# Attention stage of a transformer layer: a new order of its steps, and normalising, rope and value products done elsewhere

## The chip, the cores and the metric

The kernel runs on one core of one Trainium2 chip. The metric is the device time of one execution in microseconds (us). The core has a tensor engine (PE; its weight loads are listed as PEld), a vector engine (DVE), a scalar engine (ACT), a general engine (GpSimd, POOL in the profile) and SyncE (SP), which here only issues DMAs. Each engine works through its own program in order and waits on semaphores that the others raise.

## The reference

`x` is [4, 1024, 512] float32: 4 batches of 1024 tokens. The layer is attention with a residual, then a mixture-of-experts feed-forward part with a residual. Only the attention part changes. Cut to what matters:

```python
xn = _layernorm(x)
q = _rmsnorm((xn @ wq).reshape(b, s, H, DK), q_norm_w)      # H = 16 heads, DK = 128
latent = xn @ w_kv_down                                     # 128 wide
v = latent @ wv
k = concat(rope(latent @ w_k_rope), latent @ w_k_nope)      # 64 + 64 wide per head
k = _rmsnorm(k, k_norm_w)                                   # q is rope'd in its first 64 too
scores = (q @ k.T) / sqrt(128), causal mask
out = softmax(scores) @ v
x2 = x + out @ wo
```

The value and output weights of each head are multiplied together ahead of time, so that the kernel multiplies the probabilities with the shared 128-wide latent and the result with one [128, 512] matrix per head.

## The kernel before

The program has stages: weight preparation, attention, routing of the tokens, the experts. The attention stage is the function `attention`. It loops over 4 batches and, in each, over 8 rounds; a round handles a pair of heads. Every float32 product is made of three matmuls on split operands (`mm3`: high by high, high by low, low by high), so each operand needs a high part (an ACT copy with rounding) and a low part (a DVE subtraction).

A batch starts with its layer norm: 8 tiles of 128 tokens are normalised (DVE), turned (PE, L636), split (ACT, DVE), and the latent is made from them (L643 to L648). Nothing of the attention rounds runs in that stretch. Then a round has two kinds of step, listed by `plan`:

- "head" steps, one per tile of 128 tokens: PE projects q and k of the two heads into one PSUM bank (15 matmuls of 256 columns); ACT takes sums of squares (L439); GpSimd adds an epsilon (L397) and raises to -1/2 (L402); DVE scales k, applies rope to q and k, and multiplies q by its norm weights (L535 to L558); PE turns the four [128, 128] blocks (L706); ACT and DVE split them into `qkT_hi` and `qkT_lo`. The norm weight of k is put in here as `k_scale`.
- "softmax" steps `u`, 16 per round: the scores of query tile `t` and head `h` against keys up to `t` (so 128 to 1024 columns); DVE takes the row maximum (L578) and turns it into a shift with q's `rstd` (L581); ACT exponentiates with that `rstd` as its scale (L462); DVE takes the reciprocal of the row sum (L590) and multiplies the probabilities by it (L592); PE turns them block by block (L753); ACT and DVE split them (L410, L491). Query tiles go from the first to the last, two tiles of one head, then the same two of the other. After each such group PE makes the value product of one head (up to 256 columns wide), it is split into `oT_hi` and `oT_lo`, and `out_ps` collects both heads' outputs of a tile, which DVE adds to `acc` (L615), once per tile.

The heads of the next round are projected after the last of the 16 softmax steps has begun (`with_next and u >= STEPS` in `plan`), seven of the eight before the round ends. The turned blocks of all kinds go through a ring of two PSUM banks, `turn`, which `turn_free` guards: a use waits until the low part of the use before the last one is made. The scores and projections share another PSUM area, `slot`.

## Time and profile before

| | us |
|---|---|
| Median of 3 runs | 4169.23 (4166.03 to 4186.42) |
| The profiled execution, its own time | 4173.68 |
| Its span, first to last instruction | 4171.7 |
| Start of attention's first load to issue of its last store | 97.97 to 2808.56 |
| Stages after attention, from their first load | 2816.34 to the end |

Times within a profile are microseconds from the start of the span. "Busy" is the time in which an engine had an instruction in flight; the granted clock is TensorE's, as a share of 2.4 GHz. In a list of groups, "L753 PE MATMUL out<-in x2304 | 371.7, 289" is line 753, engine, operation, the names written and read, the count, the summed busy time and the mean ns of one.

### The profile page before, as it was taken

To read this page: it belongs to the slowest core of one execution; us is meant where nothing else is said; L and a number is where in the kernel's file an instruction comes from. 1 tells how busy PE (TensorE), PEld (TensorE's weight loads), DVE (VectorE), ACT (ScalarE), POOL (GpSimd) and SP (SyncE) were. 2 spreads that over 40 slices of the span, in tenths; PEclk is the share of its full clock that TensorE was granted. 3 is DMA by queue.
4 is the path that set the end of the run, shared out by engine and by line. 5 is a ranking of instruction groups with operands and counts; after the bars stand their busy time and mean duration, and the time that the engine had idled before them with its cause. 6 is when DMAs were issued, how large, how long until landed. Compare 5 with 4: busy or idle time off the path is not lost. (4 is left out here: it accounts for less than half of the span.)

```text
span 4171.7 us, 73966 instructions
## 1 busy us (share of the span) xinstructions
PE 3518.2 (84%) x21028; PEld 2984.5 (72%) x21029; DVE 2684.5 (64%) x6751; ACT 1814.9 (44%) x5403; POOL 1155.6 (28%) x1291
## 2 busy tenths in 40 slices
PE   2798988789889879889878898985997699999997
PEld 1687887678878768778767887874775577676776
DVE  3677877678778777787767777864654344343343
ACT  3455555455555445555545555542332233333332
POOL 1111011010110011101110011002443577777773
PEclk6899999889999989999988999997998899999999
DMA  7101001110010110100111001003231566666664
GB/s 291 51 23 45 23 23 53 44 36 23 23 45 23 39 49 23 45 23 23 53 44 36 23 23 45 23 31 107 61 81 41 144 157 167 154 152 155 155 137 71
DMA packets 91771, 288.09 MB, mean 69 GB/s; under 512 B 13761, under 2 KB 14146, under 8 KB 86274
## 3 DMA queue, kind: packets, MB, share of 16 engines
q1 hardware_dynamic: 47010, 183.52, 12.8%
q0 software_dynamic: 44640, 103.18, 11.8%
q8 instruction: 49, 0.80, 0.1%
q14 instruction: 72, 0.59, 0.1%
HBM read 199.23 MB, written 87.43 MB: 69 GB/s over the span
## 5 line engine op out<-in xcount | busy, mean ns | idle before, releaser
L397 POOL TENSOR_TENSOR at_sums_eps<-at_sums,at_att_eps 128x4 f32<-128x4 f32 x256 | 53.5, 209 | 2066.7 <-ACT at_squares L439 2066.7
L462 ACT ACTIVATE at_probs<-at_slot,at_shift,at_rstd 128x128 f32<-128x128 f32 (+7 forms) x512 | 426.3, 833 | 280.6 <-DVE at_shift L581 274.3
L410 ACT ACTIVATE at_pT_hi<-at_turn 128x512 fp32r<-128x512 f32 (+3 forms) x768 | 350.4, 493 | 420.1 <-PE at_turn L753 418.2
L753 PE MATMUL at_turn<-at_ident,at_probs 128*128 128x128 f32 x2304 | 371.7, 289 | 160.8 <-DVE at_probs L592 154.6
L439 ACT ACTIVATE at_squares<-at_slot 128x128 f32<-128x128 f32 x1024 | 268.9, 277 | 487.8 <-PE at_slot L45 487.8
L491 DVE TENSOR_TENSOR at_pT_lo<-at_turn,at_pT_hi 128x512 fp32r<-128x512 f32 (+3 forms) x768 | 401.9, 551 | 54.9 <-ACT at_pT_hi L410 50.1
L753 PEld LDWEIGHTS at_turn<-at_ident,at_probs 128*128 128x128 f32 x2304 | 258.2, 145 | 189.8 <-issue 166.0
L578 DVE TENSOR_REDUCE at_row_max<-at_slot 128x1 f32<-128x128 f32 (+7 forms) x512 | 383.9, 750 | 10.2 <-PE at_slot L685 10.0
L43 PE MATMUL at_pv<-at_pT_hi,at_lat_hi 128*128 128x256 f32 (+1 forms) x1280 | 369.6, 289 | 3.5 <-DVE at_oT_lo L491 3.4
L44 PE MATMUL at_pv<-at_pT_lo,at_lat_hi 128*128 128x256 f32 (+1 forms) x1280 | 364.0, 284 | 0.0
L45 PE MATMUL at_pv<-at_pT_hi,at_lat_lo 128*128 128x256 f32 (+1 forms) x1280 | 362.6, 283 | 0.0
L43 PE MATMUL at_slot<-at_wqk_hi,at_xT_hi 128*128 128x256 f32 x1024 | 305.1, 298 | 60.2 <-ACT at_probs L462 53.8
L43 PE MATMUL at_slot<-at_qkT_hi 128*128 128x512 f32 (+3 forms) x768 | 317.4, 413 | 0.0
L45 PE MATMUL at_slot<-at_wqk_hi,at_xT_lo 128*128 128x256 f32 x1024 | 293.5, 287 | 0.0
L44 PE MATMUL at_slot<-at_wqk_lo,at_xT_hi 128*128 128x256 f32 x1024 | 293.0, 286 | 0.0
L44 PE MATMUL at_slot<-at_qkT_lo,at_qkT_hi 128*128 128x512 f32 (+3 forms) x768 | 284.0, 370 | 0.0
L45 PE MATMUL at_slot<-at_qkT_hi,at_qkT_lo 128*128 128x512 f32 (+3 forms) x768 | 281.1, 366 | 0.0
L592 DVE TENSOR_SCALAR at_probs<-at_probs,at_row_inv 128x128 f32<-128x128 f32 (+7 forms) x512 | 266.4, 520 | 18.2
L43 PE MATMUL ex_gate_up<-ex_w_hi,ex_rowsT_hi 128*128 x640 | 268.0, 419 | 8.6 <-DVE ex_rowsT_lo L1538 2.5
L558 DVE TENSOR_TENSOR at_qk<-at_slot,at_q_norm 128x256 f32<-128x256 f32 x256 | 107.9, 421 | 256.9 <-ACT at_squares L439 256.6
L1459 POOL DMA_INDIRECT out<-ex_y,ex_token x160 | 254.4, 1590 | 53.8 <-issue 43.1
L402 POOL TENSOR_TENSOR at_rstd<-at_sums_eps,at_minus_half 128x4 f32<-128x4 f32 x256 | 258.6, 1010 | 22.2
(269 smaller groups left out, 9834.1 us busy)
## 6 DMA issues: line engine op xcount, KB each, us to landing
ex_w_raw<-in_w SPq DMA_DIRECT2D x32, 1536.0 KB, 7.5
at_wqk_hi<-scratch_w_hi SPq DMA_DIRECT2D x32, 640.0 KB, 3.9
at_wqk_lo<-scratch_w_lo SPq DMA_DIRECT2D x32, 640.0 KB, 5.1
at_wvo_hi<-scratch_w_hi SPq DMA_DIRECT2D x32, 512.0 KB, 3.6
at_wvo_lo<-scratch_w_lo SPq DMA_DIRECT2D x32, 512.0 KB, 4.5
pw_raw<-in_attn_w SPq DMA_DIRECT2D x8, 1280.0 KB, 7.9
at_x_in<-in_x SPq DMA_DIRECT2D x4, 2048.0 KB, 10.5
scratch_x<-at_acc SPq DMA_DIRECT2D x4, 2048.0 KB, 8.9
```

The costliest lines, as they stand in the source:

```text
L43: pe.matmul(out, a, b, start=start, stop=False)
L44: pe.matmul(out, a, b_rest, start=False, stop=False)
L45: last = pe.matmul(out, a_rest, b, start=False, stop=stop)
L402: nc.gpsimd.tensor_tensor(rstd[:, i, :], sums_eps[:, i, :], minus_half[:, 0:4], ALU.pow).then_inc(rstd_ready, 1)
L410: nc.scalar.activation(dst, src, ACT.Copy, **more).then_inc(signal, 1)
L439: last = nc.scalar.activation(squares[:, k, :], banks("qk", u)[:, k * DK:(k + 1) * DK], ACT.Square, accum_out=sums[:, u, k:k + 1])
L462: nc.scalar.activation(probs[:, u % 3, 0:width], banks("scores", u)[:, 0:width], ACT.Exp, bias=shift[:, u % 2:u % 2 + 1], scale=rstd[:, t, ...
L491: nc.vector.tensor_tensor(dst, src, high, ALU.subtract).then_inc(signal, 1)
L578: nc.vector.tensor_reduce(row_max[:, one], banks("scores", u)[:, 0:width], AXIS_X, ALU.max).then_inc(max_ready, 1)
L592: nc.vector.tensor_scalar(probs[:, n % 3, 0:width], probs[:, n % 3, 0:width], row_inv[:, one], None, ALU.mult).then_inc(probs_ready, 1)
L753: last = nc.tensor.transpose(turn[:, w % 2, k - blocks[0], :], probs[:, (u - 2) % 3, k * P:(k + 1) * P], ident[:])
L1459: nc.gpsimd.indirect_dma_start(out_rows, bass.IndirectOffsetOnAxis(ap=token[:, n:n + 1], axis=0), y[:, n % YS, :], None, compute_op=ALU.ad ...
```

## The change

The function `attention` is written anew; the stages after it only get three semaphores from outside (`Moved`).

- Query tiles go from the last to the first, and the two heads of a tile follow each other (`tile_of`).
- The next round's projections and turns stand between the softmax steps of the current round, at steps fixed by two tables (`project_at`, `turn_qk_at`); the next batch's layer norm stands inside the last round of the current batch (`stats_at`, `late_project_at`).
- A value product covers two tiles of both heads: up to 512 columns wide, 4 products per round where there were 8. The value products, the outputs and the projections share a ring of two PSUM banks, `misc`.
- The probabilities aren't multiplied by the inverse row sum any more. Each head's output of a tile is multiplied by it as it is added to `acc`: two `scalar_tensor_tensor` per tile where there was one addition.
- DVE multiplies the projected q and k by `norm_rows` in one instruction; GpSimd then scales both by `rstd` and applies rope, with tables that contain k's norm weight. The maximum is negated as it is taken, and the exponential has no scale.
- The x2 store and the x load are cut into pieces; `acc` is loaded from x by DMA and no longer copied by ACT.

The core of the diff (the new plan, GpSimd's and DVE's work, and PE's order within a step):

```diff
+class Body:
+
+
+    def __init__(self, steps):
+        self.steps = steps
+        self.misc, self.turns = {}, {}
+        for step in steps:
+            for what, n, back in step:
+                if what in ("values", "project", "lat"):
+                    self.misc[what, n] = len(self.misc)
+                if what == "out":
+                    for h in range(2):
+                        self.misc[what, n, h] = len(self.misc)
+                if what in ("turn_qk", "turn_x", "turn_lat"):
+                    self.turns[what, n] = len(self.turns)
+                if what == "probs":
+                    for c in range(len(key_chunks(tile_of(n)))):
+                        self.turns[what, n, c] = len(self.turns)
+
+
+def tile_of(u):
+    return TB - 1 - u // 2
+
+
+def key_chunks(t):
+    half = (t + 2) // 2
+    return [range(0, t + 1)] if t < GT else [range(0, half), range(half, t + 1)]
+
+
+def probs_place(u):
+
+    return (u % 3, 0) if u < TB else ((u // 2 + 1) % 3, u % 2 * BANK)
+
+
+GROUP = 4
+STEPS = 2 * TB
+GROUPS = STEPS // GROUP
+X_STAGES = 3
+
+
+def attention_bodies():
+    values_at = {GROUP * n + GROUP + 2: n for n in range(GROUPS)}
+    outs_at = {8: [7], 9: [6], 12: [5], 13: [4], 15: [3, 2], 16 + 4: [1], 16 + 5: [0]}
+    project_at = {1: [0], 3: [1], 5: [2], 7: [3], 9: [4], 10: [5], 11: [6], 12: [7]}
+    turn_qk_at = {4: [0], 6: [1], 8: [2], 10: [3], 12: [4], 13: [5], 14: [6], 15: [7]}
...
+    def body(after, heads, fresh, split):
+        steps = []
+        for u in range(STEPS):
+            step = softmax(u, after)
+            if fresh:
+                step += [("stats", k, 0) for k in stats_at.get(u, [])]
+                step += [("normal", k, 0) for k in stats_at.get(u - 1, [])]
+            if heads:
+                step += [("turn_qk", i, 0) for i in (late_turn_qk_at if fresh else turn_qk_at).get(u, [])]
+            if fresh:
+                step += [("turn_lat", n, 0) for n in {7: [1], 9: [0]}.get(u, [])]
+            if u >= 2:
+                step.append(("probs", u - 2, 0))
+            elif after:
+                step.append(("probs", u - 2 + STEPS, 1))
+            if fresh:
+                step += [("turn_x", k, 0) for k in stats_at.get(u - 2, [])]
+                step += [("lat", n, 0) for n in {6: [1], 8: [0]}.get(u, [])]
+            step += [("out", t, 0) for t in outs_at.get(u, [])]
+            if after:
+                step += [("out", t, 1) for t in outs_at.get(u + STEPS, [])]
+            if heads:
+                step += [("project", i, 0) for i in (late_project_at if fresh else project_at).get(u, [])]
+            if split and u == 3:
+                step.append(("split_lat", 0, 0))
+            step.append(("softmax", u, 0))
+            if u + 1 < STEPS:
+                step.append(("scores", u + 1, 0))
+            elif heads:
+                step.append(("scores", 0, -1))
+            steps.append(step)
+        return Body(steps)
+
...
...
+                    if what == "project":
+                        at = (r + 1) * TB + n
+                        tile = qk[:, n % 4]
+                        t = TB - 1 - n
+                        pool.wait_ge(summed, at + 1)
+                        nc.gpsimd.tensor_tensor(sums_eps[:, n, :], sums[:, n, :], att_eps[:], ALU.add) \
                             .then_inc(eps_added, 1)
-                        if i == 0:
-                            pool.wait_ge(exp_done, r * STEPS)
-                        pool.wait_ge(eps_added, r * TB + i + 1)
-                        nc.gpsimd.tensor_tensor(rstd[:, i, :], sums_eps[:, i, :], minus_half[:, 0:4],
-                                                ALU.pow).then_inc(rstd_ready, 1)
-
-                rounds(pool, b, step)
+                        pool.wait_ge(eps_added, at + 1)
+                        nc.gpsimd.tensor_tensor(rstd[:, n, :], sums_eps[:, n, :], minus_half[:], ALU.pow) \
+                            .then_inc(rstd_ready, 1)
+                        pool.wait_ge(misc_free, misc0 + (body.misc["project", n] + 1))
+                        pool.wait_ge(rstd_ready, at + 1)
+                        nc.gpsimd.tensor_tensor(tile, tile, rstd[:, n, :].unsqueeze(2).to_broadcast([P, 4, DK]),
+                                                ALU.mult).then_inc(qk_scaled, 1)
+                        both = tile[:, :, 0:DR].rearrange("p h (k d) -> p h k d", k=2)[:, :, :, 0:RQ]
+                        first, second = both[:, :, 0, :], both[:, :, 1, :]
+                        pool.wait_ge(qk_scaled, at + 1)
+                        for o in range(2):
+                            for kind in range(2):
+                                nc.gpsimd.tensor_tensor(
+                                    turned[:, o, 2 * kind:2 * kind + 2], both[:, 2 * kind:2 * kind + 2],
+                                    rope[:, o, t, kind].unsqueeze(1).to_broadcast([P, 2, 2, RQ]), ALU.mult) \
...
+                    for u, _ in of("softmax"):
+                        width = (tile_of(u) + 1) * P
+                        act.wait_ge(max_ready, r * STEPS + (u + 1))
+                        buffer, at = probs_place(u)
                         if u >= 3:
...
+                for u, _ in of("softmax"):
+                    width = (tile_of(u) + 1) * P
+                    one = slice(u % 2, u % 2 + 1)
+                    dve.wait_ge(slot_filled, r * STEPS + (u + 1))
+                    nc.vector.tensor_reduce(minus_max[:, one], slot[:, u % 2, 0:width], AXIS_X, ALU.max,
+                                            negate=True).then_inc(max_ready, 1)
+                for i in [n for what, n, _ in (body.steps[index - 1] if index else []) if what == "project"]:
+                    dve.wait_ge(summed, (r + 1) * TB + (i + 1))
+                    nc.vector.tensor_tensor(qk[:, i % 4], bank("project", i).rearrange("p (h d) -> p h d", h=4),
+                                            norm_rows[:], ALU.mult).then_inc(misc_free, 1)
+                for n, back in of("values"):
+                    groups = (r - back) * GROUPS + n
+                    dve.wait_ge(oT_hi_done, groups + 1)
+                    low(oT_lo[:, n % 2, :], bank("values", n), oT_hi[:, n % 2, :], misc_free)
+                    mine = slice(GROUP * n, GROUP * n + GROUP)
+                    nc.vector.reciprocal(row_inv[:, mine], row_sum[:, mine]).then_inc(inv_ready, 1)
+                for i, _ in of("turn_qk"):
+                    cols = slice((TB - 1 - i) * P, (TB - i) * P)
+                    turn_is_high("turn_qk", i)
+                    low(qkT_lo[:, :, cols], turn_bank("turn_qk", i), qkT_hi[:, :, cols], turn_lo)
+                for n, _ in of("turn_lat"):
+                    turn_is_high("turn_lat", n)
+                    nc.vector.tensor_copy(lat_raw[:, n * GT + 2:n * GT + 4, :], turn_bank("turn_lat", n)[:, 2:4, :]) \
+                        .then_inc(turn_lo, 1)
+                for u, _ in of("probs"):
+                    t, h = tile_of(u), u % 2
+                    at = t % 2 * 2 * P + h * P
+                    for c, blocks in enumerate(key_chunks(t)):
+                        there = slice(blocks[0], blocks[-1] + 1)
+                        turn_is_high("probs", u, c)
+                        low(pT_lo[:, there, at:at + P], turn_bank("probs", u, c)[:, 0:len(blocks), :],
+                            pT_hi[:, there, at:at + P], turn_lo)
...
+                for t, back in of("out"):
+                    if back == 0 and body in (first_round, batch_start) or back == 1 and body is regular:
+                        dve.wait_ge(acc_loaded[t // 2], 16 * (b + 1))
+                    dve.wait_ge(inv_ready, (r - back) * GROUPS + ((TB - 1 - t) // 2 + 1))
+                    for h in range(2):
+                        column = 2 * (TB - 1 - t) + h
+                        dve.wait_ge(misc_filled, misc0 + (body.misc["out", t, h] + 1))
+                        if h:
+                            dve.wait_ge(misc_free, misc0 + body.misc["out", t, h])
+                        nc.vector.scalar_tensor_tensor(out=acc[:, t, :], in0=bank("out", t, h),
+                                                       scalar=row_inv[:, column:column + 1], in1=acc[:, t, :],
+                                                       op0=ALU.mult, op1=ALU.add).then_inc(misc_free, 1)
+
+            run(dve, step)
...
+                    if what == "values":
+                        g = GROUPS - 1 - n
+                        u = GROUP * n + GROUP - 1
+                        pe.wait_ge(turn_lo, turn0 + (body.turns["probs", u, len(key_chunks(tile_of(u))) - 1] + 1))
+                        if n == 0 and body in (first_round, batch_start):
+                            pe.wait_ge(lat_lo_done, b + 1)
+                        into = free_bank("values", n)
+                        for k in range(2 * g + 2):
+                            a = max(0, k - 2 * g) * 2 * P
+                            mm3(nc.tensor, into[:, a:BANK], (lat_hi[:, k, :], lat_lo[:, k, :]),
+                                (pT_hi[:, k, a:BANK], pT_lo[:, k, a:BANK]), start=k == 0, stop=k == 2 * g + 1,
+                                signal=misc_filled if k == 2 * g + 1 else None)
+                    if what == "turn_qk":
+                        pe.wait_ge(rope_done, ((r + 1) * TB + n) * 2 + 2)
+                        into = free_turn("turn_qk", n)
+                        for k in range(4):
+                            last = nc.tensor.transpose(into[:, k, :], qk[:, n % 4, k, :], ident[:])
+                        last.then_inc(turn_filled, 1)
...
+                    if what == "probs":
+                        pe.wait_ge(exp_done, (r - back) * STEPS + (n + 1))
+                        buffer, at = probs_place(n)
+                        for c, blocks in enumerate(key_chunks(tile_of(n))):
+                            into = free_turn("probs", n, c)
+                            for k in blocks:
+                                last = nc.tensor.transpose(into[:, k - blocks[0], :],
+                                                           probs[:, buffer, at + k * P:at + (k + 1) * P], ident[:])
+                            last.then_inc(turn_filled, 1)
+                    if what == "out":
+                        g = n // 2
+                        if n == TB - 1:
+                            pe.wait_ge(wvo_loaded, 32 * (r + 1))
+                        pe.wait_ge(misc_free, misc0 + (body.misc["values", GROUPS - 1 - g] + 1))
+                        for h in range(2):
+                            cols = slice(n % 2 * 2 * P + h * P, n % 2 * 2 * P + (h + 1) * P)
+                            o = (GROUPS - 1 - g) % 2
+                            mm3(nc.tensor, free_bank("out", n, h), (oT_hi[:, o, cols], oT_lo[:, o, cols]),
+                                (wvo_hi[:, h, :], wvo_lo[:, h, :]), signal=misc_filled)
...
```

## Rows read from the trace of the kernel before

**Rows 1.** The page: span, and busy us (share) and instructions of each engine.

```profile
span 4171.7 us, 73966 instructions
...
PE 3518.2 (84%) x21028; PEld 2984.5 (72%) x21029; DVE 2684.5 (64%) x6751; ACT 1814.9 (44%) x5403; POOL 1155.6 (28%) x1291
```

**Rows 2.** Windows of the first batches: first heads, a round, last round, next layer norm.

```profile
core 0: us, PE busy (x) PEld busy (x) DVE busy (x) ACT busy (x) POOL busy (x), PEclk, DMA share, GB/s
...
140.00:164.00 24.00, 19.45 (x161) 18.80 (x161) 17.29 (x59) 17.06 (x78) 9.83 (x16) 1.00 0.01 2
...
400.46:479.03 78.57, 69.45 (x483) 62.19 (x481) 61.99 (x169) 41.02 (x144) 9.74 (x16) 0.96 0.08 30
714.20:780.40 66.20, 55.11 (x328) 46.67 (x328) 47.12 (x116) 28.39 (x68) 0.00 (x0) 0.90 0.12 41
780.40:838.70 58.30, 38.25 (x218) 33.25 (x219) 33.80 (x94) 23.63 (x89) 11.69 (x18) 0.73 0.22 78
```

**Rows 3.** SyncE timeline: the first load of attention, a weight load, last store, next stage.

```profile
97.97 0.34 SPq L334 DMA_DIRECT2D at_cos<-in_cos  x1
...
400.46 0.33 SPq L350 DMA_DIRECT2D at_wqk_hi<-scratch_w_hi  x1
...
2808.56 0.40 SPq L360 DMA_DIRECT2D scratch_x<-at_acc  x1
2816.34 0.34 SPq L877 DMA_DIRECT2D ft_w_raw<-in_shared_w  x1
```

**Rows 4.** Waits of TensorE in the round 400.46 to 479.03: total us, times, longest.

```profile
PE at_turn L753 <- DVE at_probs L592: 4.9, 4, 2.9
...
PE at_turn L706 <- DVE at_qkT_lo L568: 2.1, 2, 1.1
```

**Rows 5.** Windows: a slice at the start of that round.

```profile
405.46:410.46 5.00, 3.39 (x13) 2.80 (x14) 3.54 (x14) 2.73 (x11) 0.00 (x0) 0.50 0.00 0
```

**Rows 6.** TensorE timeline: start us, duration us; matmuls back to back.

```profile
455.14 0.40 PE L43 MATMUL at_out_ps<-at_wvo_hi,at_oT_hi 128*128 128x512 f32 x1
455.37 0.39 PE L44 MATMUL at_out_ps<-at_wvo_lo,at_oT_hi 128*128 128x512 f32 x1
...
463.52 0.28 PE L45 MATMUL at_slot<-at_wqk_hi,at_latT_lo 128*128 128x256 f32 x1
463.64 0.60 PE L706 MATMUL at_turn<-at_ident,at_qk 128*128 128x128 f32 x4
464.00 0.36 PE L43 MATMUL at_slot<-at_wqk_hi,at_xT_hi 128*128 128x256 f32 x1
```

**Rows 7.** Groups by line over the span: count, busy us, mean ns.

```profile
L592 DVE TENSOR_SCALAR at_probs<-at_probs,at_row_inv 128x128 f32<-128x128 f32 (+7 forms) x512 | 266.4, 520 | 18.2
...
L615 DVE TENSOR_TENSOR at_acc<-at_out_ps,at_acc 128x512 f32<-128x512 f32 x256 | 174.5, 682 | 19.7 <-PE at_out_ps L45 19.7
...
L581 DVE TENSOR_SCALAR at_shift<-at_row_max,at_rstd 128x1 f32<-128x1 f32 x512 | 109.7, 214 | 18.1
...
L544 DVE TENSOR_TENSOR at_turned<-at_qk,at_cos 128x128 f32<-128x128 f32 x256 | 75.0, 293 | 26.6
...
L511 DVE TENSOR_SCALAR at_xn<-at_x_in,at_mean_var,at_ln_rstd 128x512 f32<-128x512 f32 x32 | 16.9, 540 | 8.2 <-POOL at_ln_rstd L390 8.2
```

**Rows 8.** Groups of that round by form: a split on both engines, a row maximum.

```profile
L491 DVE TENSOR_TENSOR at_pT_lo<-at_turn,at_pT_hi 128x512 fp32r<-128x512 f32 x12 | 8.1, 686 | 1.1 <-ACT at_pT_hi L410 1.0
...
L410 ACT ACTIVATE at_pT_hi<-at_turn 128x512 fp32r<-128x512 f32 x12 | 7.0, 602 | 10.4 <-PE at_turn L753 10.4
...
L578 DVE TENSOR_REDUCE at_row_max<-at_slot 128x1 f32<-128x768 f32 x2 | 1.9, 950 | 0.0
```

**Rows 9.** GpSimd groups over the span.

```profile
L402 POOL TENSOR_TENSOR at_rstd<-at_sums_eps,at_minus_half 128x4 f32<-128x4 f32 x256 | 258.6, 1010 | 22.2
...
L1468 POOL TENSOR_TENSOR ex_w_lo<-ex_w_raw,ex_w_hi x31 | 211.3, 6817 | 10.0 <-ACT ex_w_hi L1518 9.5 <-issue 0.3
...
L397 POOL TENSOR_TENSOR at_sums_eps<-at_sums,at_att_eps 128x4 f32<-128x4 f32 x256 | 53.5, 209 | 2066.7 <-ACT at_squares L439 2066.7
```

921 lines of the change are left out of this document (421 added, 500 removed).

## The prediction

> **What bounds the kernel now.** I read the page first: PE is busy 84% of the span [rows 1], but that is a mean over stages. The change touches attention alone, whose loads begin at 97.97 us and which stores last at 2808.56; the next stage's first load is at 2816.34 [rows 3]. The windows cut attention into its repeating parts [rows 2]. A round takes 78.57 us, and PE is busy in 69.45 of them, DVE in 61.99, ACT in 41.02, GpSimd in 9.74. The last round of a batch, which has no next heads, takes 66.20; the layer norm and first heads of the next batch take 58.30, with PE busy in 38.25 at a granted clock of 0.73. So a batch costs 58.30 + 66.20 + 7 x 78.57 = 674.5 us, and its layer norm adds some 46 us to eight whole rounds.
>
> Within a round the waits show where PE stands [rows 4]: 4.9 us for normalised probabilities and 2.1 for the low part of turned heads. The first lie at the round's start, where the granted clock is 0.50, its 1.2 GHz level [rows 5]; over the round it is 0.96. PE is near its limit, DVE not far behind, and a wait is nearly always for the chain PE, ACT, DVE, PE.
>
> **PE's own work in a new round.** Starts, not durations, give the rate, since matmuls overlap: 512 columns every 0.23 us, 256 every 0.12, a turn of four blocks 0.36 [rows 6], so about 0.4 with its neighbours and 0.105 per block. Projections: 8 x 15 x 0.12 = 14.4. Turned heads: 8 x 0.4 = 3.2. Turned probabilities: 72 x 0.105 = 7.6. Scores: 27,648 columns at 0.23 per 512 are 12.4; short ones and masks make it 13.8. Outputs: 48 x 0.23 = 11.0. Values were 96 matmuls of 256 and 24 of 128, 13.7 us; now they are 48 of 512 and 12 of 256, 12.5: wider matmuls have the same columns, so sharing gives only 1.2. Sum: 62.5, and 63 with the seams.
>
> **DVE.** Gone are the multiplication of the probabilities (16 x 0.520 = 8.3) and the shift (16 x 0.214 = 3.4) [rows 7], and rope, k's scaling and 12 reciprocals, some 13 by the same count, of which rope's two products at 0.293 are the bulk. Added are 8 more additions of 512 columns at 0.68, 5.5 us [rows 7], and 2.1 for a projection's product over 512 columns. DVE falls from 61.99 to about 45 busy us. That doesn't shorten the round by itself; it shortens the turn of a PSUM bank.
>
> **GpSimd.** Per tile it now does 0.21 + 1.01 with a handover of 0.08 [rows 9], then a product of 512 elements and six operations of 64. The nearest row is the 3072-element subtraction of 6.82 us [rows 9], 2.2 ns per element; with 0.2 fixed this gives 1.33 and 0.34 each, 0.3 back to back. With handovers a tile costs 4.7 us (bounds: 3.9, if the small ones cost the 0.21 of the four-element row; 7.9, if each of their four runs of 16 elements costs 0.21). Eight tiles are 38 us of a round, hidden on the whole, but tiles 5, 6, 7 come close together.
>
> **The round, walked.** PE goes through each step in order, so I laid 16 steps end to end with these durations. The stalls come from the rings of two banks. One in full, step 4: PE issues the turn of tile 0's heads (0.4), the first chunk of probabilities (0.4), and then needs the first bank again. That turn is filled 0.6 after the step's start; ACT's high part takes 0.60 more [rows 8], so 1.25. DVE has the row maximum before it (0.95 us for its 768 columns, [rows 8]), then the projection's product (0.68, queued ahead of the low part), then the low part (0.69): the bank is free at 2.4, PE came at 0.8, stall 1.65. The same way: entering step 3, 1.7 (the chunks wait on ACT and DVE behind the value split); step 5, 1.0 (a projection waits for an output's addition in the `misc` ring); step 6, 1.75; 8, 1.55; 9, 0.85; 12, 1.35; 13, 0.35; 14, 0.65; 15, 2.4. Sum 13.3. So 63 + 13.3 = 76.3, plus some tenths for restarts: I take 76.5 us against 78.57. The long wait at the old round's start and its low clock go, but the stalls are spent again in small pieces, none long enough, I judge, to lower the clock.
>
> **Between batches.** The last round now holds the next layer norm. PE gets 9.5 more (8 turns, 24 latent matmuls, 8 turned blocks), DVE 19 (8 statistics, normalisations and splits at 0.5 to 0.7 each, latent copies), and the eight projections are crowded into steps 7 to 13, so that GpSimd's 38 us follow from there. I estimate 90 us, bounds 82 and 105, for what was 66.20 + 58.30 = 124.5 less the 12.4 of next heads that a whole round has: 90 against 124.5.
>
> **The start and the end.** Loads begin at 98 as before. The tiles' layer norm is a chain of about 4 us each (0.54 to normalise [rows 7], 1.25 to turn at the low clock, 0.60 and 0.69 to split [rows 8], the rest for the next tile's statistics): 32 us, to 136; latent and first projection to 148; then GpSimd's 8 x 4.7, and the first scores are filled at 190. Before, projections were through at 164 with the round under way [rows 2]. This costs some 26 us. A last round without next heads is 57, the tail of values, outputs and a four times smaller last store 12.
>
> **The sum.** 190 + 72 (first round, no work of a round before) + 24 x 76.5 = 1836 + 3 x 78 (first of a batch, with the latent's split) + 3 x 90 + 57 + 12 = 2671, where the next stage began at 2816. It gains 145 us and the stages after it are unchanged. The profiled execution's own time is 4173.68, the median 4169.23, 4.5 less: 4169 - 145 = 4024, so **4025 us**, 3.5% faster. Same means within 0.5%, 4148 to 4190, which is what a measurement of this kernel can tell.
>
> **Rivals.** *Rings don't stall* (0.15). If the waits hid behind PE's work, a round would be 68: 8.5 x 29 rounds = 247 less, 3780. For: DVE has 30% idle. Against: order, not load, makes the stalls. *GpSimd becomes the bound* (0.17), the case on the other side. Turning tile 7's heads in step 15 is ready 54.35 + 3p into the round, with p the cost of a tile; PE asks at 69.85. Above p = 5.17 each 0.1 costs 0.3 per round. Over 29 rounds, the start and three batch ends that is 87p - 450 + 32(p - 4.7): the gain of 145 is gone at p = 6.3; p = 6.5 gives 4200, p = 7.9 gives 4365. For: no row has GpSimd on runs of 16 elements with two operands. Against: DVE's rope product on the same strided views costs 0.29 for 128 elements [rows 7], as much as its smallest contiguous operations. The Trainium skill, "GPSIMD Engine Reference", section "Performance pitfalls for Q7 kernels", says that many small read commands cost about 102 cycles each; if each run were one, a tile would be near the upper bound. No row here shows it. *Longer waits in a round than I walked* (0.12): a round of 80 to 81, the same places, gives 4130 to 4160; GpSimd isn't its cause. *The forecast* (0.56), own range 3930 to 4110, from 73.5 to 79 per round and the bounds of 90.
>
> **Range and chances.** 3880 to 4200 holds the forecast, the longer waits, the near part of GpSimd's case and a third of the first rival: 0.8. Faster: 0.56 + 0.15 + 0.05 of the longer waits and GpSimd's low end = 0.76; same 0.07; slower 0.17.
>
> **What would show it.** Per round: the distance of two loads of `wqk_hi`, 76.5. PE's waits on the turn bank (for `qkT_lo` and `pT_lo`) should top its list, with 13 us of idle time per round, and the granted clock be 1.00. GpSimd's seven new operations should sum to 3.3 us per tile; if its rope operations take over 0.5 us each, PE waits for GpSimd at the last turned head and I am wrong. DVE's busy share should fall from 79% to about 60%. If PE idles under 6 us per round, the first rival holds.

## The result, and the profile after

The changed kernel takes 4063.02 us (median of 4, 4061.55 to 4065.12) where the kernel before took 4175.59 in the same comparison: a ratio of 0.9738, interval 0.9719 to 0.9757. It is 2.6% faster; 4025 was predicted, with a range of 3880 to 4200.

The page of the profile after, with span and busy time, answers to [rows 1]:

```profile
span 4063.4 us, 67370 instructions
...
PE 3418.7 (84%) x19108; PEld 2767.8 (68%) x19109; DVE 2238.7 (55%) x3946; ACT 1701.9 (42%) x5019; POOL 1886.1 (46%) x3139
```

TensorE is as busy in share as before, DVE has 446 us less and GpSimd 731 more. The loads of `wqk_hi`, one per round, cut attention into pieces. Windows of the changed kernel: an ordinary round, the round with the next layer norm inside, and the first round of the next batch. They answer to [rows 2]:

```profile
core 0: us, PE busy (x) PEld busy (x) DVE busy (x) ACT busy (x) POOL busy (x), PEclk, DMA share, GB/s
...
400.38:477.00 76.62, 67.22 (x423) 56.04 (x422) 47.86 (x80) 37.88 (x133) 32.03 (x73) 1.00 0.09 31
706.90:809.35 102.45, 83.97 (x495) 68.69 (x493) 67.33 (x121) 44.66 (x146) 36.96 (x86) 0.97 0.15 51
809.35:885.45 76.10, 64.96 (x413) 54.57 (x412) 47.53 (x78) 38.34 (x131) 33.48 (x75) 1.00 0.23 79
```

A round went from 78.57 to 76.62 us, 2.5% less. The large difference is between batches: 102.45 us stand where 66.20 + 58.30 = 124.5 stood. SyncE's timeline, as in [rows 3], shows where attention ends:

```profile
400.38 0.33 SPq L407 DMA_DIRECT2D at_wqk_hi<-scratch_w_hi  x1
...
2705.58 0.35 SPq L945 DMA_DIRECT2D ft_w_raw<-in_shared_w  x1
```

The next stage begins at 2705.58, before at 2816.34: 110.8 us less. The stages after it take 4063.4 - 2705.58 = 1357.8 where they took 1355.4. So all of the gain lies in attention. By the medians of this comparison the gain is 4175.59 - 4063.02 = 112.6 us.

TensorE's waits in the ordinary round, against [rows 4]:

```profile
PE at_turn L792 <- DVE at_qkT_lo L611: 3.9, 3, 1.4
PE at_misc L43 <- DVE at_acc L720: 3.3, 5, 0.8
PE at_turn L764 <- DVE at_qkT_lo L611: 1.1, 1, 1.1
PE at_turn L792 <- DVE at_pT_lo L611: 0.9, 1, 0.9
```

There are ten short waits, 9.1 us in sum, and they are of two kinds: a use of the `turn` ring waits for a low part (5.9), a use of the `misc` ring waits for an output's addition to `acc` (3.3). The long wait for the normalised probabilities is gone, and with it the half clock of [rows 5]: the granted clock of the whole round is 1.00.

The sum of the waits is no smaller, though. In the round before, this third wait stood beside the two of [rows 4]:

```profile
PE at_slot L43 <- ACT at_probs L462: 1.9, 1, 1.9
```

Together they are 8.9 us, against 9.1 now. The 1.95 us that a round gains are TensorE's own busy time, 69.45 against 67.22. Taken from each start in TensorE's timeline to the next, without the waits, the scores take 14.8 us instead of 17.5 (in the round before, the first of them ran at the half clock), the value products 12.95 instead of 14.5, and the outputs 13.5 instead of 11.7; the rest is within 0.4.

GpSimd's new work for one tile, in its timeline (start, duration):

```profile
439.85 0.20 POOL L497 TENSOR_TENSOR at_sums_eps<-at_sums,at_att_eps 128x4 f32<-128x4 f32 x1 [7.04 <-ACT at_squares L602]
440.13 1.01 POOL L500 TENSOR_TENSOR at_rstd<-at_sums_eps,at_minus_half 128x4 f32<-128x4 f32 x1
441.29 1.04 POOL L504 TENSOR_TENSOR at_qk<-at_qk,at_rstd 128x512 f32<-128x512 f32 x1
442.40 1.16 POOL L511 TENSOR_TENSOR at_turned<-at_qk,at_rope 128x64 f32<-128x64 f32 x4
443.64 0.32 POOL L516 TENSOR_TENSOR at_qk<-at_turned 128x64 f32<-128x64 f32 x1
443.92 0.32 POOL L518 TENSOR_TENSOR at_qk<-at_turned 128x64 f32<-128x64 f32 x1
```

From 439.85 to 444.24 it is 4.39 us per tile, where 4.7 was estimated.

### The profile page after: what moved, and what is told of

The parts are those of the page before. It is cut to its first block and busy times, and to the rows that moved or that the text cites. A ratio compares the mean times of both kernels' runs of the same rounds, so it can differ in the third digit from the quotient of the medians.

```text
span 4063.4 us, 67370 instructions
## 1 busy us (share of the span) xinstructions
PE 3418.7 (84%) x19108; PEld 2767.8 (68%) x19109; DVE 2238.7 (55%) x3946; ACT 1701.9 (42%) x5019; POOL 1886.1 (46%) x3139
## 5 line engine op out<-in xcount | busy, mean ns | idle before, releaser
L652 DVE TENSOR_REDUCE at_minus_max<-at_slot 128x1 f32<-128x512 f32 (+7 forms) x512 | 386.4, 755 | 393.7 <-PE at_slot L829 393.6
L526 ACT ACTIVATE at_pT_hi<-at_turn 128x384 fp32r<-128x384 f32 (+3 forms) x768 | 364.1, 494 | 423.5 <-PE at_turn L792 423.2
L559 ACT ACTIVATE at_probs<-at_slot,at_minus_max 128x512 f32<-128x512 f32 (+7 forms) x512 | 383.2, 748 | 174.4 <-DVE at_minus_max L652 171.0
L611 DVE TENSOR_TENSOR at_pT_lo<-at_turn,at_pT_hi 128x384 fp32r<-128x384 f32 (+3 forms) x768 | 408.1, 549 | 61.8 <-ACT at_pT_hi L526 54.7
L602 ACT ACTIVATE at_squares<-at_misc 128x128 f32<-128x128 f32 x1024 | 269.5, 278 | 384.6 <-PE at_misc L45 384.6
L720 DVE SCALAR_TENSOR_TENSOR at_acc<-at_misc,at_row_inv,at_acc 128x512 f32<-128x512 f32 x512 | 382.8, 748 | 39.3 <-PE at_misc L45 13.0
L43 PE MATMUL at_misc<-at_wqk_hi,at_xT_hi 128*128 128x256 f32 x1024 | 312.4, 305 | 65.0 <-DVE at_acc L720 62.9
L511 POOL TENSOR_TENSOR at_turned<-at_qk,at_rope 128x64 f32<-128x64 f32 x1024 | 297.4, 322 | 20.1
L45 PE MATMUL at_misc<-at_wqk_hi,at_xT_lo 128*128 128x256 f32 x1024 | 290.1, 283 | 0.0
L44 PE MATMUL at_misc<-at_wqk_lo,at_xT_hi 128*128 128x256 f32 x1024 | 289.7, 283 | 0.0
```

Source lines behind the costliest of these rows:

```text
L43: pe.matmul(out, a, b, start=start, stop=False)
L44: pe.matmul(out, a, b_rest, start=False, stop=False)
L45: last = pe.matmul(out, a_rest, b, start=False, stop=stop)
L511: nc.gpsimd.tensor_tensor(turned[:, o, 2 * kind:2 * kind + 2], both[:, 2 * kind:2 * kind + 2], rope[:, o, t, kind].unsqueeze(1).to_broadca ...
L526: nc.scalar.activation(dst, src, ACT.Copy).then_inc(signal, 1)
L559: nc.scalar.activation(probs[:, buffer, at:at + width], slot[:, u % 2, 0:width], ACT.Exp, bias=minus_max[:, u % 2:u % 2 + 1], accum_out=ro ...
```

## The experiments

The kernel before ran beside each group of experiments; its medians there were 4159.30 (`e_turn_last`, `e_pool1`, `e_pool2`, `e_rope_dve`), 4170.01 (`e_values_256`, `e_norm_even`, `e_split_first`, `e_short_split`), 4158.24 (`e_norm_apart`, `e_heads_late`, `e_norm_probs`) and 4171.29 (`e_combined`). With the 4175.59 beside the changed kernel they differ by 0.4%, so small effects are read from the length of a round in the profile, and not from the totals alone: an ordinary round of the changed kernel takes 76.62 to 76.70 us, except the first behind a batch's start, and 76.6 in the two other kernels that leave it alone. Ratios are always to the kernel before. The two GpSimd runs and the one with rope on DVE were each executed once and have no interval.

**Where do the waits in a round come from?** The first theory was that of the prediction: what is queued ahead of a split sets the wait. The heads' turns went to the end of their step, behind the scores, on all three engines:

```diff
-            if heads:
+            late = not fresh and u != STEPS - 1
+            if heads and not late:
                 step += [("turn_qk", i, 0) for i in (late_turn_qk_at if fresh else turn_qk_at).get(u, [])]
...
                 step.append(("scores", u + 1, 0))
+            if heads and late:
+                step += [("turn_late", i, 0) for i in turn_qk_at.get(u, [])]
```

> No work is taken away: the turn of the next heads moves from before a step's probabilities to the end of the step, behind the scores, in all rounds but the last of a batch. Theory (rings of two banks set the stalls): the three waits of TensorE for the heads' low part in steps 4, 6 and 8, 1.37 + 1.31 + 1.21 = 3.9 us of a round, go, and perhaps half a us comes back elsewhere; a round of 73 to 73.5 instead of 76.6, in 29 rounds 90 to 105 us, so 3958 to 3975. Rival (VectorE's and ScalarE's work is simply as long, and the wait only comes later): a round stays at 76 to 77 and the time at 4045 to 4070.

It took 4072.61 us, ratio 0.979 (0.9773 to 0.9807), with a round of 77.08: longer, not shorter. The theory's numbers failed, and the rival's were missed narrowly (77 and 4070 were its upper ends). Its waits of TensorE in the round 400.69 to 477.77:

```profile
PE at_turn L803 <- DVE at_qkT_lo L618: 3.1, 3, 1.1
PE at_misc L43 <- DVE at_qk L663: 2.5, 3, 1.6
PE at_misc L43 <- DVE at_acc L727: 1.6, 4, 0.6
PE at_turn L775 <- DVE at_pT_lo L618: 1.0, 2, 0.8
PE at_turn L803 <- DVE at_pT_lo L618: 0.9, 1, 0.9
```

The `turn` ring costs 5.0 instead of 5.9, the `misc` ring 4.1 instead of 3.3, now above all for the projection's product (L663). The wait changed rings.

The next run turned DVE's order around: the low part of the heads ahead of the projection's product.

```diff
+                for i, _ in of("turn_qk"):
+                    cols = slice((TB - 1 - i) * P, (TB - i) * P)
+                    turn_is_high("turn_qk", i)
+                    low(qkT_lo[:, :, cols], turn_bank("turn_qk", i), qkT_hi[:, :, cols], turn_lo)
                 for i in [n for what, n, _ in (body.steps[index - 1] if index else []) if what == "project"]:
...
                 for n, back in of("values"):
...
-                for i, _ in of("turn_qk"):
...
```

> The changed kernel, but in each step the vector engine makes the low part of the turned heads before the projection's product (0.69 us), which stood ahead of it. Theory (what stands ahead of that split in the vector engine's queue sets the wait of the next turn; the splits' high part is ready 1.25 us into the step): the waits in steps 4, 6 and 8 fall by 0.4 each and those in 12 and 13 by 0.2, a round of 75.2 to 75.8, 4020 to 4045 us. Rival (waits come back one step on): 76.3 to 76.9, 4055 to 4072.

4144.47 us, ratio 0.9945 (0.9923 to 0.9967), a round of 79.16. Both expectations were wrong: 2.5 us more. The waits in the round from 404.04:

```profile
PE at_misc L43 <- DVE at_qk L660: 4.1, 3, 1.6
PE at_turn L792 <- DVE at_qkT_lo L611: 3.2, 3, 1.1
PE at_misc L43 <- DVE at_acc L720: 1.7, 4, 0.8
...
```

The split's own waits fell (5.0 to 4.1 us for `qkT_lo`), but less than the 1.6 computed, and 4.1 us of waits for the product came. DVE's groups in the same round say why, the changed kernel's row last:

```profile
L611 DVE TENSOR_TENSOR at_qkT_lo<-at_turn,at_qkT_hi 128x512 fp32r<-128x512 f32 x8 | 5.5, 692 | 15.4 <-ACT at_qkT_hi L526 15.3
```

```profile
L611 DVE TENSOR_TENSOR at_qkT_lo<-at_turn,at_qkT_hi 128x512 fp32r<-128x512 f32 x8 | 5.4, 674 | 0.8 <-ACT at_qkT_hi L526 0.8
```

DVE stands idle for 15.4 us ahead of the heads' splits (0.8 in the changed kernel), the longest time 4.45, with the product queued behind. Not all of it is new: ahead of the value split (`oT_lo`) it had been idle for 11.1 us and now is for 1.1, so the net is 4.6 us. "Ready 1.25 us into the step" had been true of TensorE's queue, not of DVE's, which runs ahead in some steps. An engine that works in order shouldn't wait for the other ring's next hand-over while finished work stands behind it.

**Is a shorter split worth its time?** Only one of four blocks of the heads' low part was made (in all but the stretch before the first round; the scores use stale values in the others):

```diff
-                    low(qkT_lo[:, :, cols], turn_bank("turn_qk", i), qkT_hi[:, :, cols], turn_lo)
+                    kept = slice(0, 4 if body is prologue else 1)
+                    low(qkT_lo[:, kept, cols], turn_bank("turn_qk", i)[:, kept], qkT_hi[:, kept, cols], turn_lo)
```

> The changed kernel, but the low part of the turned heads is made for one of the four blocks only (of q's first head), except before the first round; the scores use what is left in the other three. That leaves 8 x some 0.45 us of vector work out of a round. Theory (the splits' duration adds one to one to the waits of the ring of two turn banks): the waits for it fall by 0.3 to 0.45 at seven of eight places, a round of 73.3 to 74.5, 3960 to 4000 us. Rival (the sum of the waits in a round is kept by the chain of scores, maximum, exponential and turns, wherever the single wait stands): 76 to 76.7.

3988.99 us, ratio 0.9565 (0.9545 to 0.9584), a round of 74.1. DVE has 2.8 us less per round (47.86 to 45.06) and the round is 2.5 shorter; TensorE's marked waits fall from 9.1 to 6.5 us. The theory held: the vector work taken away here, which holds a bank of the `turn` ring, counts nearly in full, although DVE idles for more than a third of the round.

**Does the output scaling pay?** The probabilities were multiplied by the inverse row sum again, with both heads' outputs in one bank and one plain addition per tile:

```diff
+                    nc.vector.tensor_scalar(probs[:, buffer, at:at + width], probs[:, buffer, at:at + width],
+                                            row_inv[:, n:n + 1], None, ALU.mult).then_inc(probs_ready, 1)
...
-                        nc.vector.scalar_tensor_tensor(out=acc[:, t, :], in0=bank("out", t, h),
-                                                       scalar=row_inv[:, column:column + 1], in1=acc[:, t, :],
-                                                       op0=ALU.mult, op1=ALU.add).then_inc(misc_free, 1)
+                    nc.vector.tensor_tensor(acc[:, t, :], bank("out", t), acc[:, t, :], ALU.add).then_inc(misc_free, 1)
```

> One part undone: the vector engine multiplies the probabilities by the inverse row sum again (0.52 us on average, 16 per round), before they are turned, and both heads' outputs of a tile are collected in one bank and added to acc by one plain addition (8 x 0.75 us less). The net is some 2.3 us more of vector work per round and a longer path from the exponential to the turn. Theory (vector time shortens waits and nothing else, and the 2 steps between exponential and turn hide the multiplication): a round of 77 to 79.5, 4075 to 4150 us. Rival (the freed multiplication is where the round's gain came from): 81 or more, 4190 us and over.

4028.32 us, ratio 0.9685 (0.9667 to 0.9703), faster than the changed kernel, which neither side expected. Window and waits of its round:

```profile
400.38:475.18 74.80, 67.28 (x423) 57.94 (x422) 50.22 (x100) 37.87 (x133) 32.68 (x73) 0.98 0.09 32
```

```profile
PE at_turn L794 <- DVE at_qkT_lo L610: 5.3, 3, 2.2
PE at_turn L766 <- DVE at_qkT_lo L610: 1.0, 1, 1.0
...
PE at_misc L43 <- DVE at_pT_lo L610: 0.2, 1, 0.2
```

DVE is busy 2.4 us longer per round (50.22 against 47.86), and the round is 1.8 us shorter. The waits point to the ring: scaled outputs use a `misc` bank per head, 16 per round, and with 4 value products and 8 projections that is 28 uses; collected outputs make 20. The waits of the `misc` ring fall from 3.3 to 0.2, and the longer DVE queue gives 1.4 of it back at the `turn` ring (5.9 to 7.3, the last 0.2 for the multiplication itself). So this part of the change, taken alone, costs time, although it saves DVE work. Two things change for the `misc` ring at once, and no run here parts them: the 28 uses become 20, and DVE's time on outputs, with a bank held, falls from 16 x 0.748 = 12.0 us to 8 x 0.686 = 5.5.

The gain would be larger but for the clock. Behind TensorE's wait of 2.15 us, which ended at 429.85, its granted clock was 0.50 for a while, and 512-column matmuls started 0.43 us apart instead of 0.23:

```profile
430.38:432.38 2.00, 2.00 (x7) 1.61 (x6) 0.57 (x2) 1.37 (x3) 1.77 (x6) 0.50 0.00 0
```

```profile
431.83 0.63 PE L43 MATMUL at_misc<-at_wvo_hi,at_oT_hi 128*128 128x512 f32 x1
432.26 0.63 PE L44 MATMUL at_misc<-at_wvo_lo,at_oT_hi 128*128 128x512 f32 x1
```

Two outputs of this round ran so, at a cost of some 1.2 us (an estimate, 6 x 0.2).

**Shared value products.** Each was made as two of up to 256 columns:

```diff
-                        for k in range(2 * g + 2):
...
+                        for j in range(2):
+                            part = slice(j * 2 * P, (j + 1) * 2 * P)
+                            last = 2 * g + j
+                            for k in range(last + 1):
+                                mm3(nc.tensor, into[:, part], (lat_hi[:, k, :], lat_lo[:, k, :]),
+                                    (pT_hi[:, k, part], pT_lo[:, k, part]), start=k == 0, stop=k == last,
+                                    signal=misc_filled if j and k == last else None)
```

> The changed kernel, but each shared value product is made as two products of up to 256 columns (both heads of one query tile), one behind the other in the same bank: the same columns, twice the matmuls. Theory (sharing is worth only the matmuls' fixed part, 13.7 against 12.5 us per round): a round of 77.3 to 78.1 instead of 76.6, 33 rounds, so 4090 to 4110 us, 0.7 to 1.1% over the changed kernel. Rival (a wide product is what made the round shorter): above 78.6, 4130 us or more.

4061.92 us, ratio 0.9744 (0.9723 to 0.9765), a round of 76.73 with the changed kernel's waits to a tenth. 48 more matmuls per round cost 0.1 us. Theory and rival both priced this step too high: between 256 and 512 columns only the number of columns counts.

The run doesn't undo all of the sharing, though: it has none of the 128-column matmuls of before, and still one product for both heads. From start to start in the round shown, the value products took 14.5 us before, 12.95 in the changed kernel and 13.0 here. So sharing is worth 1.6 us of TensorE's time per round, and nearly all of it is in what this run keeps. TensorE's timeline of the kernel before shows one part:

```profile
427.31 0.28 PE L43 MATMUL at_pv<-at_pT_hi,at_lat_hi 128*128 128x256 f32 x1
...
427.66 0.22 PE L43 MATMUL at_pv<-at_pT_hi,at_lat_hi 128*128 128x128 f32 x1
...
427.95 0.85 PE L753 MATMUL at_turn<-at_ident,at_probs 128*128 128x128 f32 x6
```

Three matmuls of 256 columns take 0.35 us there, and three of 128 take 0.29. Twelve of 256 in place of 24 of 128 are thus 0.9 us less (an estimate from these rows). The rest was not split.

**GpSimd.** One (`range(1)`) or two more `pow` instructions of 1.01 us were put into each tile's chain:

```diff
                         pool.wait_ge(qk_scaled, at + 1)
+                        for k in range(2):
+                            nc.gpsimd.tensor_tensor(spare[:, k, :], att_eps[:], minus_half[:], ALU.pow).then_inc(spared, 1)
```

> GpSimd raises one more [128, 4] tile to a power per projected tile, 1.01 us, so its cost per tile goes from 4.35 to 5.4. Theory (GpSimd is hidden up to about 5.2 us per tile, then tiles 5, 6 and 7 queue up and each 0.1 costs 0.3 per round): a round 76.6 to 77.5; the start 8 and each batch end about 8 longer; 4095 to 4125. Rival (GpSimd is idle over half of a round, so it never shows): a round of 76.6, under 4075.

> Two such powers per tile, 6.4 to 6.5 us per tile. Theory: TensorE waits 3 to 4 us for GpSimd at the last turned head of every round; a round of 79.5 to 80.5, 4200 to 4260, which is not faster than the kernel before. Rival (hidden behind the rest of the round): 76.6 to 77 per round, under 4110.

One more: 4088.26 us, a round of 76.83. Two more: 4221.56, rounds of 80.4 to 81.2. The second one's first wait in the round from 422.99:

```profile
PE at_turn L767 <- POOL at_qk L521: 4.3, 1, 4.3
...
```

By GpSimd's timeline a tile takes 5.39 us in the first of the two runs and 6.37 in the second. The ordinary round has a threshold and not a slope from the start: at 5.39 GpSimd is still hidden there, at 6.37 it sets the round at the last turned heads. The total of the first was 7 us under what the theory gave. Attention ended 23.1 us later in it than in the changed kernel. Of that, 14.6 lie where the heads are crowded, at the three batch ends and the rounds after them (103.37 and 81.17 at the first, against 102.45 and 76.10; in the round after it TensorE waits 4.9 us for GpSimd), 6.5 up to the end of the first round and the rest in small pieces.

**Rope on DVE again**, all six operations, with the scaling by `rstd`, behind the projection's product:

```diff
-                        nc.gpsimd.tensor_tensor(tile, tile, rstd[:, n, :].unsqueeze(2).to_broadcast([P, 4, DK]),
-                                                ALU.mult).then_inc(qk_scaled, 1)
...
+                    nc.vector.tensor_tensor(tile, tile, rstd[:, i, :].unsqueeze(2).to_broadcast([P, 4, DK]),
+                                            ALU.mult).then_inc(qk_scaled, 1)
...
```

> Scaling and rope go back from GpSimd to VectorE, directly behind the projection's product; GpSimd keeps the power. Some 15 us more work on VectorE per round, and it also waits 1.3 us for GpSimd's power in every tile, with the low parts of the turn ring queued behind. Theory (what is queued ahead of a low part on VectorE is what TensorE waits for): a round of 84 to 92, 4280 to 4500. Rival (VectorE is idle 38% of the round and takes it up): 77 to 79, under 4140.

4503.54 us, rounds of 91.7, as the theory said, 3 us over its range in total:

```profile
433.81:525.49 91.68, 71.83 (x423) 59.53 (x422) 61.26 (x136) 37.94 (x133) 9.69 (x16) 0.94 0.07 26
```

```profile
PE at_turn L794 <- DVE at_qkT_lo L593: 8.1, 3, 3.6
PE at_misc L43 <- DVE at_acc L722: 7.5, 5, 2.9
...
```

13.4 us more DVE work per round lengthen it by 15.1: TensorE's marked waits are 19.8 us instead of 9.1, and it is busy 4.6 longer, with a granted clock of 0.94 over the round. DVE is busy in only 67% of it. So rope can't stand on DVE at this place, directly behind the product and ahead of the low parts. Whether it could stand behind them was not tried, and so it isn't shown that the interleaved order needs rope on GpSimd.

**The layer norm and first heads inside the last round.** Undone alone: the steps that stand before the first round were put behind a last round without heads.

```diff
+    batch_end = Body(body(True, False, False, False).steps + first_steps)
...
-            body(True, True, False, False), body(True, True, True, False), body(True, False, False, False),
+            body(True, True, False, False), batch_end, body(True, False, False, False),
```

> One part undone: the next batch's layer norm and first heads stand behind the last round of a batch, in the steps that the changed kernel uses before its first round, and no longer inside that round. Theory (most of the gain came from putting them inside): a last round without heads of 57 to 60, then 65 to 75 for layer norm and heads at a partly low clock, so 124 to 135 instead of 102.5, three times: 4125 to 4165 us. Rival (the round with the layer norm inside is so crowded that putting it there gained nothing): 102 to 108, 4063 to 4080.

4159.72 us, ratio 1.0005 (0.9995 to 1.0016): as slow as the kernel before. Windows of its batch end (last round; layer norm and heads; the next round) and of a slice in the layer norm:

```profile
704.68:764.68 60.00, 54.52 (x303) 43.65 (x302) 41.86 (x73) 28.95 (x76) 5.12 (x13) 1.00 0.17 62
764.68:835.41 70.73, 39.62 (x230) 32.58 (x229) 31.49 (x59) 19.05 (x78) 30.62 (x68) 0.79 0.11 34
835.41:914.29 78.88, 62.36 (x373) 51.69 (x374) 42.12 (x67) 36.12 (x123) 35.34 (x80) 0.89 0.18 64
```

```profile
776.00:800.00 24.00, 7.33 (x27) 4.93 (x28) 12.07 (x26) 3.58 (x6) 5.76 (x12) 0.50 0.17 47
```

Its three batch ends take 130.73, 133.90 and 134.01 us, where the changed kernel has 102.45, 102.26 and 103.23, and with the round after each the three cost 96.1 us more; its ordinary rounds stay at 76.6, and its start is 2.3 shorter. Attention ends at 2799.16, 93.6 later than in the changed kernel. So putting the layer norm and the first heads inside is worth 93.6 of the 110.8 us between the profiles.

What the rest of the rewriting is worth is less sure. The profiles leave 17 us for it. But the profiled execution of the kernel before took 4173.68 us, and beside this run its median was 4158.24: against that, nothing is left. SyncE's loads show where it goes: an ordinary round saves 1.9 us, but from the load of a batch's last ordinary round to the first load of the next batch this run takes 628.6 us over the three batch ends, where the kernel before took 605.3.

**Why was that round 102 and not 90?** Two runs. In the first, ordinary rounds use the crowded tables of that round, without a layer norm:

```diff
-                step += [("turn_qk", i, 0) for i in (late_turn_qk_at if fresh else turn_qk_at).get(u, [])]
+                step += [("turn_qk", i, 0) for i in late_turn_qk_at.get(u, [])]
...
-                step += [("project", i, 0) for i in (late_project_at if fresh else project_at).get(u, [])]
+                step += [("project", i, 0) for i in late_project_at.get(u, [])]
```

> The changed kernel, but its ordinary rounds use the late tables of the round with the layer norm: projections in steps 7 to 13, turned heads in steps 10 to 15, in place of 1 to 12 and 4 to 15. Theory (crowding has a price, since vector engine and GpSimd work for the heads fall together): a round of 79 to 83, 4130 to 4240 us; how much above 76.6 it is tells how much of the missing 12 us of the round with the layer norm is crowding alone. Rival (where the heads stand doesn't matter as long as they stand inside the round): 76 to 77.5, 4063 to 4090.

4068.38 us (2 runs), ratio 0.9782 (0.9758 to 0.9807), rounds of 76.5 and 77.3 in turn. The theory failed: crowding alone costs under a microsecond. What is missing belongs to the layer norm. Here is the longest of TensorE's waits in the changed kernel's window 706.90 to 809.35:

```profile
PE at_turn L770 <- DVE at_pT_lo L611: 8.7, 5, 3.6
...
```

The turns of x (L770) are further uses of the `turn` ring in the steps with eight blocks of probabilities, and wait 8.7 us. The second run took the pairs of tiles out of the steps with a value product:

```diff
-    stats_at = {0: [0, 1], 1: [2], 2: [3], 3: [4, 5], 4: [6], 5: [7]}
+    stats_at = {0: [0], 1: [1, 2], 2: [3], 3: [4], 4: [5], 5: [6, 7]}
```

> The changed kernel, but in the round that holds the next batch's layer norm the two pairs of tiles go to other steps: the turns of x stand 1, 2, 1, 1, 1, 2 in steps 2 to 7 (they stood 2, 1, 1, 2, 1, 1), so that no pair falls into a step with a value product. Theory (the missing 12 us of that round are queueing of the layer norm behind value products, the longest wait of 3.6 us at the pair in step 2): that round 98 to 100 instead of 102.5, three of them, 4051 to 4058 us. Rival (the work has to be done somewhere, the waits come back in the next steps, as they did when the heads' turns were moved): 101.5 to 103, no change.

4056.62 us, ratio 0.9727 (0.9707 to 0.9747), which can't be told apart from the changed kernel's 0.9738. The total lies in the theory's range, the round of 100.64 in neither one's, and the next takes 78.38 (2.3 more). The turns of x wait 10.6 us instead of 8.7, where the theory had them waiting less: as the rival had it, the wait stays with the ring, whichever tile comes first. What differs between the two kernels in these windows is the clock:

```profile
707.36:808.00 100.64, 80.74 (x495) 66.17 (x493) 67.15 (x121) 44.82 (x146) 36.62 (x86) 1.00 0.15 52
808.00:886.38 78.38, 68.11 (x413) 57.00 (x412) 47.81 (x78) 38.30 (x131) 33.46 (x75) 0.96 0.22 76
```

The granted clock is 1.00 where the changed kernel has 0.97, and 0.96 where it has 1.00. TensorE is busy 3.2 us less in the first window and 3.2 more in the second. The changed kernel has such a round itself: after its third batch end it takes 78.32 us, at a clock of 0.96. Over all three batch ends, each with the round after it, the run with evened turns is 3.1 us shorter, which is not a difference that these runs can show.

**Together.** Collected outputs, the heads' turns behind the scores, evened turns of x (the diffs above):

> Three edits of earlier runs together on the changed kernel: probabilities multiplied by the inverse row sum with one bank and one addition per tile's output (that run: 4028.32, a round of 74.9), the heads' turns at the end of a step, behind the scores (that run: 4072.61, a round of 77.1), and the evened turns of x. Theory (both rings of two banks take their share of the waits; with the misc ring's eight uses fewer, the turns behind the scores no longer run into it, so the 1.56, 0.79 and 0.74 us that this order lost there are gone): a round of 73.0 to 74.2 instead of 74.9, and 2 us less per batch end, so 3975 to 4010 us. Rival (a wait taken away comes back in the next step, whatever the misc ring does; the wait is the chain of turn, split, scores): 74.7 to 75.5, 4020 to 4045 us.

3975.81 us (5 runs, 3973.80 to 3983.02), ratio 0.9537 (0.9518 to 0.9555): 2.0 points below the changed kernel. Window and waits of its round:

```profile
394.19:467.55 73.36, 66.78 (x423) 56.65 (x422) 49.80 (x100) 38.22 (x133) 32.74 (x73) 1.00 0.09 32
```

```profile
PE at_turn L805 <- DVE at_qkT_lo L617: 3.1, 3, 1.1
PE at_misc L43 <- DVE at_pT_lo L617: 1.1, 1, 1.1
...
PE at_misc L43 <- DVE at_qk L674: 0.4, 1, 0.4
```

The evened turns of x touch no ordinary round, so there the two other edits compare: the late turns lost 0.45 us per round when the `misc` ring was full (77.08 against 76.63), and gain 1.5 with it relieved (73.36 against 74.9). The wait for the projection's product of 2.5 us for the `misc` ring is down to 0.4, as the theory had it. The two edits are worth more together than apart.

Rings are only part of the reason. TensorE's marked waits fall by 1.0 us (7.5 to 6.5). The longest wait for `qkT_lo` is now 1.1 us instead of 2.2, and the granted clock of the round is 1.00 instead of 0.98: the two outputs that ran at 0.50 are back at full rate, and the outputs take 11.95 us from start to start instead of 12.96. The turned heads take 0.6 more. So up to 1 us of the 1.5 is the clock. No run parts it from the waits.

## Why the prediction was right, point by point

- **A round: 76.5 predicted, 76.63 measured.** That it fits so closely is luck. The two parts were 63 of own work and 13.3 of stalls; the timeline has 67.4 of own work and 9.1 of marked waits, so two errors of 4 us cancel. Own work was underpriced above all at the outputs (13.5 us, 11.0 priced), then at the scores (14.8 for 13.8), the projections (15.0 for 14.4), the values (12.95 for 12.5) and the turned heads (3.6 for 3.2). A part is one of bookkeeping: after a wait the next matmul starts 0.33 behind the first instead of 0.23 (the rows below), which the walk had in the stall and the profile has in the work; for ten waits that is 1 us. The waits stood where they had been walked, each shorter: entering step 3, 0.90 for 1.7; step 4, 1.37 for 1.65; 5, 0.81 for 1.0; 6, 1.31 for 1.75; 8, 1.21 for 1.55; 9, 0.55 for 0.85; 12, 0.75 for 1.35; 13, none for 0.35; 14, 0.39 for 0.65; 15, 1.84 in two for 2.4. So the mechanism, short stalls at the two rings in the places named, is shown, and both sizes were off. TensorE's timeline at an output after a wait and at step 4, then DVE's at step 4:

```profile
411.78 0.50 PE L43 MATMUL at_misc<-at_wvo_hi,at_oT_hi 128*128 128x512 f32 x1 [0.78 <-DVE at_acc L720]
412.11 0.40 PE L44 MATMUL at_misc<-at_wvo_lo,at_oT_hi 128*128 128x512 f32 x1
...
428.24 0.38 PE L764 MATMUL at_turn<-at_ident,at_qk 128*128 128x128 f32 x2
...
430.43 0.55 PE L792 MATMUL at_turn<-at_ident,at_probs 128*128 128x128 f32 x3 [1.37 <-DVE at_qkT_lo L611]
```

```profile
429.09 0.68 DVE L656 TENSOR_TENSOR at_qk<-at_misc,at_norm_rows 128x512 f32<-128x512 f32 x1
429.69 0.68 DVE L611 TENSOR_TENSOR at_qkT_lo<-at_turn,at_qkT_hi 128x512 fp32r<-128x512 f32 x1
```

  The product stands ahead of the split, the split ends at 430.37, and TensorE goes on at 430.43, 2.2 us behind the heads' turn at 428.24; the walk had 2.4.
- **DVE** fell to 47.86 us per round (45 estimated), and as predicted that did not shorten the round by itself. The prediction counted the output scaling as a price of 5.5 us of DVE time; its real price is in the `misc` ring, with eight further uses and 6.5 us more of DVE time while a bank is held, which made it a net loss of 1.8 us per round. That was not foreseen.
- **Shared value products** were priced at 1.2 us per round, 13.7 against 12.5. From start to start they took 14.5 and 12.95, so 1.6. The run with halves of 256 shows that only 0.1 of it is the width above 256.
- **GpSimd**: 4.39 us per tile against 4.7, so its rope operations take 0.32 and not what the upper bound had. The rival's threshold of 5.17 is nearer 5.4 in an ordinary round (0.2 us longer at 5.39); beyond it, at 6.37, the round is 4.1 us longer, where 3 us per microsecond from 5.17 would give 3.6. The rule of the Trainium skill that was weighed there, "GPSIMD Engine Reference", section "Performance pitfalls for Q7 kernels", would have put a tile near the upper bound if each run of 16 elements were such a command; the rows of 0.32 us show no such cost.
- **Start, first rounds of a batch**: first scores filled at 187.0 (mask matmul, L829), 190 predicted; batch starts 76.1, 76.1 and 78.3 against 78.
- **Between batches: the term that was mis-sized.** 90 us were taken, inside bounds of 82 to 105; it measured 102.45, 102.26 and 103.23, 37.9 us more in sum. With +4.7 from 24 rounds, -3.5 from the batch starts (their clock is 1.00, 1.00 and, in the one of 78.32, 0.96) and -4.5 from the start, the last round and the tail taken together, that makes the 34.6 by which attention ended later than the 2671 of the sum. The estimate put 9.5 us of TensorE's added work on a round of 76.5, which is 86, and left 4 for everything else. In fact the marked waits are 18.3 us instead of an ordinary round's 9.1, and 8.7 of them are at uses of the `turn` ring for x. TensorE's own work, start to start, is 84.1 instead of 67.4. Of these 16.7 more, the layer norm's own matmuls are 10.3 (9.5 priced). The outputs take 2.8 more (two more of them lie between these two loads), and turned probabilities and scores 4.3 more. A part of that is the clock, 0.97 over the round and 0.84 from 728.00 to 749.00, around a wait of 3.6 us at the turns of x; the prediction named no low clock here. The run with evened turns, at 1.00, has 80.9 us of own work and 19.7 of waits, so some 3 of the missing 12 us are the clock, and the others are waits and work. The mechanism, overlap of the layer norm and first heads with a round, was right and is 93.6 us of the gain.
- **The rivals**: TensorE's marked waits are 9.1 us per round, above the 6 that the first rival set, and the round isn't 68. GpSimd isn't the bound: in ordinary rounds TensorE never waits for it. It does for 14.4 us between 150 us and the end of the first round, 1.1 us in each round after a batch end, and there for 4.9 with 1.0 us more per tile. Longer waits were not found in the ordinary round, only at the batch ends. No stall of the ordinary round was long enough to lower the clock, as the prediction judged.

What stays open: what the rewriting is worth without the overlap, between nothing and 17 us. Why the low clock falls into a batch end in one case and into the round after it in another. And whether the number of uses of the `misc` ring or DVE's time per use is what the scaled outputs cost.

## What to carry to other kernels

Where engines hand work on through a ring of two banks, count the uses of each ring and the time from filling to freeing, not the busy share: 2.4 us more vector work in all, with eight uses and 6.5 us of held bank fewer, made a round 1.8 us shorter. A wait removed in one ring is only a gain if the next ring has room, so try such edits together as well as apart (+0.45 alone, -1.5 combined, of which up to 1 was TensorE's clock). Check a sum that fits by its parts: 63 + 13.3 and 67.4 + 9.1 are the same 76.5. And look between the repeating parts first: 94 of 111 us came from filling the stretch between batches, where TensorE was idle and its clock low.

## What the runs showed of the hardware

On GpSimd a two-operand product over 512 elements with one operand broadcast took 1.04 us, and 64 elements in four runs of 16 took 0.32 (0.29 each, four in a row: the rows above). In the run with rope on DVE the same two took 0.69 and 0.22 there. A `scalar_tensor_tensor` of 512 elements on DVE took 748 ns where a plain product of the same size took 686. Twice the matmuls at half the width (256 columns for 512) cost 0.1 us in 76.6; three matmuls of 128 columns took 0.29 us where three of 256 took 0.35. In the layer norm apart, with TensorE busy in 7.33 of 24 us, the granted clock was 0.50, its level of 1.2 GHz, and in the ordinary round shown, with ten waits of 0.4 to 1.4 us, it was 1.00. In the run with the probabilities normalised it was 1.00 in that round up to a wait of 2.15 us, and then 0.50 from 430.38 to 432.38, with 512-column matmuls 0.43 us apart instead of 0.23.
